# Moving the second attention burst of a fused attention and expert kernel from unit 33 to unit 30

## The chip, the cores and the metric

The kernel runs on the 8 cores of one Trainium2 chip. Every core does the same work on its own 4 of the 32 sequences (1024 tokens), with no exchange between cores. The metric is the device time in microseconds of the slowest core.

## The reference

For every token, the layer-normalised input `xn` goes both into attention over a sliding window and into a mixture of experts, and both results are added to the input:

```python
xn = _layernorm(x)
# attention: 16 heads of width 8, each query sees 64 keys (its own and the 63 before it)
scores = einsum('blhd,blwhd->blwh', q, k_win) * dh ** -0.5
out    = einsum('blwh,blwhd->blhd', softmax(scores, axis=w), v_win) @ Wo.T
# experts: 32 routed ones of width 64 (top 8 by a grouped router) and a shared one of width 128
g = silu(einsum('th,eih->tei', h, w_gate)); u = einsum('th,eih->tei', h, w_up)
routed = einsum('tei,ehi->th', g * u * combine[:, :, None], w_down)
shared = (silu(h @ sh_gate.T) * (h @ sh_up.T)) @ sh_down.T
return x + attention(xn) + routed + shared
```

## The kernel before

**Blocks and units.** A core's 1024 tokens are two blocks of 512. Experts are taken two at a time (width 128), and the shared expert stands last, so there are 17 weight groups and, with two blocks, 34 units, numbered 0 to 33 (even: block 0, odd: block 1; 32 and 33 are the shared expert). The engines run programs written out by hand, each in order, with semaphores between them.

**One unit.** TensorE makes `gate(n)` and `up(n)`, each a product of three float32r matmuls (lines 588 to 590). ScalarE takes the silu (L964), VectorE multiplies it with the up part (`hidden_up`, L1197). Later, for the routed experts, TensorE broadcasts the routing weights into the bank `pC` (`combine_broadcast`, L692) and VectorE multiplies by them (`hidden_weighted`, L1207). ScalarE rounds the result to its high part (`high`, L972), GpSimd makes the low part (`low`, L516), and TensorE multiplies both with the down weights into `pO` (`down`, lines 588 to 590 again). `gate(n)` can start when `hidden_up(n - 2)` has read the bank that it takes.

**The plan.** Lists computed at the top fix which units are weighted (`weighted_at`) and which `down` is done (`down_at`) at each unit. At a unit in `ATT_AT` eight are weighted (or as many as are there) and up to eight downs fit. Otherwise the pace is a row of `PACE`, picked by how many bursts lie behind.

**Attention.** A block's attention has four steps.
1. Value matmuls (`values`, L635 and L638), one call for each half of the block, at the units of `V_AT`. ScalarE copies each result out with four activations (L925).
2. Eight units (from `MAX_FROM`) with two `max_scores` each (L655). VectorE takes the maxima (L1173), and after the last of them four small operations split them (`max_parts`, L1182 to L1185).
3. `max_rows` at the unit of `ROWS_AT`: four transposes (L666), a copy to `MT` by ScalarE (L935), and three DMAs on SyncE's queue (L445) that put the rows under the queries.
4. The burst at the unit of `ATT_AT`: 16 score matmul groups (L746), their exponentials (`exps`, L980), and 8 `weigh` steps (L769), with eight weighted units and some downs between them. The first score group waits for the three DMAs. VectorE divides in three pieces (`normalise`, L1224 to L1230): piece 0 after `weigh` 3, between the sixth and the seventh `hidden_weighted`; pieces 1 and 2 after the last one. `project_out` (L779) follows in two parts, after pieces 1 and 2.

Values, maxima, rows and scores all use the two banks `pF0` and `pF1` in turn: the use number i waits until use i - 2 has been read out. The `weigh` pieces take over the gate and up banks, so the gate after the burst waits for piece 0, the up after it for piece 1, and the gate after that for piece 2. At the very end `finish` (L1238) adds the residual and SyncE stores (L451).

**Order within a burst.** ScalarE runs `exps(k)` for k from 0 to 15 and a `high` behind each odd k. `high(w)` waits for `hidden_weighted(w)`.

Of the kernel before, what the change touches and what calls it, by code (L numbers as in the profile page):

```python
# [9 lines left out]
def attention_and_experts(nc: bass.Bass, x, x_t, w_front, k_init_t, v_init, gate_bias, w_experts, out):  # L10
# [51 lines left out]
    WARM_UP = (13, 2, 3)  # L62


    ATT_AT = {19: 0, 33: 1}
    PARTS_AT = 7
    HIGH_AT = 1
    FIRST_WEIGHTED = 9
# [11 lines left out]
    for n in range(UNITS):  # L80
        if n in ATT_AT:
            count = BURST_WEIGHTED
        elif n < FIRST_WEIGHTED:
            count = 0
        else:
            pace = PACE[sum(n > a for a in ATT_AT)]
            count = pace[n % len(pace)]
        for _ in range(count):
            if wk <= n and wk < UNITS:
                weighted_at[n].append(wk)  # L90
                weighted_step[wk] = n
                wk += 1
        for slot in range(NU if n in ATT_AT else 2):
            if dk not in weighted_step:
                break
            if n in ATT_AT:

# [4 lines left out]
            if slot < ready_at:  # L102
                if n in ATT_AT:
                    down_at[n].append(None)
# [8 lines left out]

    V_AT = {6: (0, 0), 7: (0, 1), 28: (1, 0), 29: (1, 1)}
    ROWS_AT = {8: [("c", 0)], 17: [("m", 0)], 29: [("m", 1)]}
    MAX_FROM = {9: 0, 20: 1}
    MAX_STEP = 2
    MAX_AT = {n + i: (b, MAX_STEP * i, MAX_STEP * (i + 1))  # L120
# [2 lines left out]
    for n in range(UNITS):  # L123
        if n in ROWS_AT:
            beside[n] += ROWS_AT[n]
        if n in V_AT:
            beside[n].append(("v", *V_AT[n]))
        if n in MAX_AT:
            b, k0, k1 = MAX_AT[n]
            beside[n] += [("max", b, k) for k in range(k0, k1)]  # L130
        if n in ATT_AT:
            beside[n] += [("s", ATT_AT[n], k) for k in range(2 * SEQ * NQ)]
# [1202 lines left out]
```

## Time and profile before

| | us |
|---|---|
| three runs | 165.17, 163.83, 175.61 (median 165.17) |
| the profiled execution | 166.07 |
| its span on the slowest core (core 1) | 164.3 |
| spans of the other cores | 159.1 to 162.8 |
| TensorE busy | 138.7 (84%) |
| VectorE busy | 122.1 (74%) |
| ScalarE, GpSimd busy | 95.8 (58%), 87.0 (53%) |

The span is the time from the first to the last instruction of core 1. The page that comes with it gives busy times and the clock granted to TensorE, in tenths of full speed, over 40 slices. The other views are asked for by stretch: the timeline (instructions in order of time, with the idle time before each and what ended it), the chain of work that ended last, and the windows (busy time of each engine in a stretch). PEclk and "clock" are the granted share of 2.4 GHz.

### The profile page before, as it was taken

To read this page: it belongs to the slowest core of one execution; us is meant where nothing else is said; L and a number is where in the kernel's file an instruction comes from. 1 tells how busy PE (TensorE), PEld (TensorE's weight loads), DVE (VectorE), ACT (ScalarE), POOL (GpSimd) and SP (SyncE) were. 2 spreads that over 40 slices of the span, in tenths; PEclk is the share of its full clock that TensorE was granted. 3 is DMA by queue.
4 is the path that set the end of the run, shared out by engine and by line. 5 is a ranking of instruction groups with operands and counts; after the bars stand their busy time and mean duration, and the time that the engine had idled before them with its cause. 6 is when DMAs were issued, how large, how long until landed. Compare 5 with 4: busy or idle time off the path is not lost.

```text
span 164.3 us, 3824 instructions; the slowest of 8 cores (159.1 to 164.3 us)
## 1 busy us (share of the span) xinstructions
PE 138.7 (84%) x1490; PEld 101.9 (62%) x1490; DVE 122.1 (74%) x260; ACT 95.8 (58%) x175; POOL 87.0 (53%) x84
## 2 busy tenths in 40 slices
PE   6585999970399999989399869999999999699981
PEld 6474868740277666756277656667677767477750
DVE  5899999999929977885433986985788344447993
ACT  8973498980075553545868735423352766887830
POOL 8696769980056449339456534163091355366630
PEclk9955799997559999999999987999999999999999
DMA  4910329589999932003002989930010000000003
GB/s 133 240 35 0 96 48 341 88 168 125 126 125 196 393 104 80 4 0 108 0 6 69 128 80 143 129 97 0 0 54 0 0 12 0 4 4 4 2 4 128
DMA packets 17264, 13.44 MB, mean 82 GB/s; under 512 B 6495, under 2 KB 14814, under 8 KB 17246
## 3 DMA queue, kind: packets, MB, share of 16 engines
q1 hardware_dynamic: 16238, 10.64, 36.7%
q10 hardware_dynamic: 1008, 2.56, 5.8%
q8 instruction: 12, 0.20, 0.5%
q14 instruction: 6, 0.05, 0.2%
HBM read 9.27 MB, written 3.77 MB: 79 GB/s over the span
## 4 chain that ended last, share of the span: by engine, by line
PE 50%; DVE 36%; issue 5%; DMA 5%; SPq 1%; POOL 1%; ACT 0%; DVEq 0%
PE pR L588 7%; PE pR L589 6%; PE pR L590 6%; PE pC L692 5%; PE pF L655 5%; PE pO L588 4%; DVE KS L1058 4%; PE pR L769 4%; DVE RD L1229 3%; PE pF L746 3%; PE pO L589 3%; PE pO L590 3%; DVE HID L1207 3%; DMA QS<-MT 2%; DMA X<-x 2%
## 5 line engine op out<-in xcount | busy, mean ns | idle before, releaser
L516 POOL TENSOR_TENSOR HL<-HID,HH 128x512 fp32r<-128x512 f32 x34 | 43.8, 1287 | 49.3 <-ACT HH L972 49.3
L964 ACT ACTIVATE SG<-pR 128x512 f32<-128x512 f32 x28 | 16.7, 598 | 40.0 <-PE pR L590 39.9
L588 PE MATMUL pR<-xh,gu_hi 128*128 128x512 f32 x68 | 32.7, 481 | 8.0 <-DVE HID L1197 7.6
L1197 DVE TENSOR_TENSOR HID<-pR,SG 128x512 f32<-128x512 f32 x28 | 19.2, 690 | 20.0 <-issue 13.1
L1207 DVE TENSOR_TENSOR HID<-HID,pC 128x512 f32<-128x512 f32 x32 | 21.8, 681 | 10.9 <-PE pC L692 10.9
L589 PE MATMUL pR<-xl,gu_hi 128*128 128x512 f32 x68 | 27.7, 407 | 0.0
L590 PE MATMUL pR<-xh,gu_lo 128*128 128x512 f32 x68 | 27.4, 403 | 0.0
L972 ACT ACTIVATE HH<-HID 128x512 fp32r<-128x512 f32 x34 | 21.5, 633 | 9.8 <-DVE HID L1207 4.3
L1173 DVE TENSOR_REDUCE NM<-pF 128x4 f32<-128x512 f32 x32 | 20.5, 684 | 2.6 <-PE pF L655 2.5
L588 PEld LDWEIGHTS pR<-xh,gu_hi 128*128 128x128 f32 x68 | 13.6, 200 | 11.0 <-issue 8.0
L980 ACT ACTIVATE PT<-pF 128x512 f32<-128x512 f32 x32 | 17.3, 594 | 3.0 <-PE pF L746 3.0
L588 PE MATMUL pO<-HH,d_hi 128*128 128x512 f32 x34 | 17.1, 504 | 0.0
L692 PE MATMUL pC<-CTP,SEL 96*128 96x512 bf16 x32 | 12.4, 389 | 5.4 <-DVE HID L1207 5.3
L590 PEld LDWEIGHTS pR<-xh,gu_lo 128*128 128x128 f32 x68 | 13.2, 194 | 3.3
L493 POOL TENSOR_TENSOR gu_lo<-w_raw,gu_hi 128x512 fp32r<-128x512 f32 (+1 forms) x9 | 11.3, 1251 | 6.8 <-ACT gu_hi L865 6.8
L589 PEld LDWEIGHTS pR<-xl,gu_hi 128*128 128x128 f32 x68 | 13.4, 198 | 2.3
L589 PE MATMUL pO<-HL,d_hi 128*128 128x512 f32 x34 | 13.7, 402 | 0.0
L590 PE MATMUL pO<-HH,d_lo 128*128 128x512 f32 x34 | 13.6, 401 | 0.0
L746 PEld LDWEIGHTS pF<-QS,KS 128*128 128x128 bf16 x256 | 9.0, 100 | 5.3 <-issue 5.0
L746 PE MATMUL pF<-QS,KS 128*128 128x64 bf16 x256 | 10.6, 196 | 1.3 <-DMA QS<-MT 1.3
L655 PEld LDWEIGHTS pF<-KS,QS 128*64 128x64 bf16 x256 | 7.8, 112 | 6.1 <-issue 6.1
L769 PE MATMUL pR<-PT,V 128*32 128x64 f32 x512 | 10.9, 228 | 0.0
(140 smaller groups left out, 236.4 us busy)
## 6 DMA issues: line engine op xcount, KB each, us to landing
w_raw<-w_experts ACTq DMA_DIRECT2D x6, 384.0 KB, 4.8
QS<-q_dram SPq DMA_DIRECT2D x4, 384.0 KB, 12.2
KS<-k_dram SPq DMA_DIRECT2D x4, 384.0 KB, 13.9
KS<-k_dram SPq DMA_DIRECT2D x4, 288.0 KB, 12.3
w_raw<-w_experts SPq DMA_DIRECT2D x2, 384.0 KB, 6.6
q_dram<-QP SPq DMA_DIRECT2D x2, 384.0 KB, 5.1
k_dram<-KP SPq DMA_DIRECT2D x2, 384.0 KB, 6.0
X<-x SPq DMA_DIRECT2D x2, 256.0 KB, 3.8
```

Of the source, the lines that this page charges most:

```text
L516: pool.tensor_tensor(HL[:, n % HH_SLOTS, :], HID[:, n % HID_SLOTS, :], HH[:, n % HH_SLOTS, :].bitcast(f32), ALU.subtract).then_inc(s_hl, 1)
L588: nc.tensor.matmul(dst, hi, m_hi, start=start, stop=False)
L589: nc.tensor.matmul(dst, hi, m_lo, start=False, stop=False)
L590: return nc.tensor.matmul(dst, lo, m_hi, start=False, stop=stop)
L692: nc.tensor.matmul(pC[:, :], SEL[:, j * P:(j + 1) * P], CTP[:, b * TB:(b + 1) * TB], start=True, stop=True).then_inc(s_cb, 1)
L746: last = nc.tensor.matmul(dst[:, i * WIN:(i + 1) * WIN], KS[:, w % 2, h, s, (w // 2) * P:(w // 2 + 1) * P], QS[:, h, q0:q0 + WIN], start=T ...
L769: last = nc.tensor.matmul(dst[32 * g:32 * g + 32, cols], V[:, u, v0:v0 + HG * DH], p, start=i % 2 == 0, stop=i % 2 == 1)
L972: nc.scalar.activation(HH[:, n % HH_SLOTS, :], HID[:, n % HID_SLOTS, :], copy).then_inc(s_hh, 1)
L980: nc.scalar.activation(PT[:, k % 4, :], front("s", b, k)[:, :], ACT.Exp).then_inc(used("s", b, k)[0], 1)
L1173: v.tensor_reduce(NM[:, t, hg * HG:(hg + 1) * HG], front("max", b, k)[:, :].rearrange("p (h r) -> p h r", h=HG), AX.X, ALU.max, negate=Tru ...
L1197: v.tensor_tensor(HID[:, n % HID_SLOTS, :], up_bank(n)[:, :], silu_at(n), ALU.mult).then_inc(s_h1, 1)
L1207: v.tensor_tensor(h, h, pC[:, :], ALU.mult).then_inc(s_hid, 1)
```

## The change

The second burst is put at unit 30 and not at unit 33. The two value calls of block 1 go from units 28 and 29 to units 26 and 27, which also hold the last four `max_scores` calls of that block (units 20 to 27, unchanged). The max rows of block 1 go from unit 29 to unit 28.

```diff
-    ATT_AT = {19: 0, 33: 1}
+    ATT_AT = {19: 0, 30: 1}
...
-    V_AT = {6: (0, 0), 7: (0, 1), 28: (1, 0), 29: (1, 1)}
-    ROWS_AT = {8: [("c", 0)], 17: [("m", 0)], 29: [("m", 1)]}
+    V_AT = {6: (0, 0), 7: (0, 1), 26: (1, 0), 27: (1, 1)}
+    ROWS_AT = {8: [("c", 0)], 17: [("m", 0)], 28: [("m", 1)]}
```

In `beside[n]` rows stand first, then values, then maxima. At units 26 and 27 each engine therefore takes the value call and then the two maxima. The plan follows from `ATT_AT`, by its own arithmetic:

```
before: 30 weighted [24] down [22]   31 weighted [25] down [23]   32 weighted [] down []
        33 weighted [26..33] down [24, 25, -, -, 26, 27, 28, 29]   behind the loop: down 30, 31, 32, 33
after:  30 weighted [24..30] down [22, 23, -, -, 24, 25, 26, 27]
        31 weighted [31] down []     32 weighted [32] down []      33 weighted [33] down [28, 29]
        behind the loop: down 30, 31, 32, 33
```

Units up to 29 have the same plan in both. Units 32 and 33 need no routing weight, so weighting them issues no instruction on TensorE or VectorE.

## Rows read from the trace of the kernel before

**Rows 1.** The page: clock granted to TensorE in 40 equal slices, in tenths.
```profile
PEclk9955799997559999999999987999999999999999
```

**Rows 2.** Windows: stretch, length, busy us and instructions by engine, clock, DMA share, GB/s.
```profile
125.00:138.40 13.40, 13.36 (x67) 9.57 (x66) 6.85 (x14) 7.83 (x20) 4.98 (x5) 1.00 0.01 4
```

**Rows 3.** The chain that ended last, from 153 us: start, length, what.
```profile
156.39 1.31 DVE O L1230
...
160.16 0.30 DVE O L1230
...
161.09 0.69 DVE X L1238
```

**Rows 4.** Timeline, values of block 1 at unit 28 and what follows.
```profile
126.05 0.43 PE L635 MATMUL pF<-WF,xnT 128*64 128x128 f32 x2
127.11 0.48 PE L588 MATMUL pO<-HH,d_hi 128*128 128x512 f32 x1
127.45 0.90 ACT L925 ACTIVATE V<-pF 64x128 f32<-64x128 f32 x4 [0.69 <-PE pF L638]
```

**Rows 5.** The chain that ended last: the two max score calls of unit 26.
```profile
120.87 0.57 PE pF L655 x16
```

**Rows 6.** Timeline, from gate 28 through the max rows to the start of burst 1.
```profile
125.27 0.39 PE L588 MATMUL pR<-xh,gu_hi 128*128 128x512 f32 x1
...
126.16 0.60 ACT L964 ACTIVATE SG<-pR 128x512 f32<-128x512 f32 x1 [2.49 <-PE pR L590]
...
130.21 0.58 ACT L935 ACTIVATE MT<-pF 48x512 bf16<-48x512 bf16 x1
...
130.81 1.80 SPq L445 DMA_DIRECT2D QS<-MT  x3
...
131.45 0.40 PE L588 MATMUL pR<-xh,gu_hi 128*128 128x512 f32 x1
...
132.15 0.39 PE L588 MATMUL pO<-HH,d_hi 128*128 128x512 f32 x1
...
138.40 0.64 PE L746 MATMUL pF<-QS,KS 128*128 128x64 bf16 x16
```

**Rows 7.** L445's DMAs: time to landing in block 1; chain, timeline in block 0.
```profile
DMA to landing us min/median/max: 2.1/2.1/2.2
...
74.70 3.83 DMA QS<-MT
...
79.11 0.63 PE L746 MATMUL pF<-QS,KS 128*128 128x64 bf16 x16 [1.26 <-DMA QS<-MT]
```

**Rows 8.** Timeline, burst 1: end of normalise piece 0, last exponentials, last weigh.
```profile
153.47 0.43 DVE L1230 TENSOR_TENSOR O<-O,RD 128x256 f32<-128x256 f32 x1
...
154.12 1.07 ACT L980 ACTIVATE PT<-pF 128x512 f32<-128x512 f32 x2
...
155.38 0.65 PE L769 MATMUL pR<-PT,V 128*32 128x64 f32 x32
```

**Rows 9.** Timeline, end of burst 0: a wait, the last weigh, and gate 21.
```profile
95.96 0.39 PE L692 MATMUL pC<-CTP,SEL 96*128 96x512 bf16 x1 [1.94 <-DVE HID L1207]
...
100.40 0.65 PE L769 MATMUL pR<-PT,V 128*32 128x64 f32 x32
...
104.10 0.48 PE L588 MATMUL pR<-xh,gu_hi 128*128 128x512 f32 x1
```

**Rows 10.** Timeline, the last us: low part, wait of the last projection, stores.
```profile
156.25 1.29 POOL L516 TENSOR_TENSOR HL<-HID,HH 128x512 fp32r<-128x512 f32 x1 [0.67 <-ACT HH L972]
...
160.50 0.49 PE L779 MATMUL pO<-O,WF 128*128 128x128 f32 x2 [0.83 <-DVE O L1230]
```

**Rows 11.** The page, costliest groups: busy us, mean ns of one, idle before.
```profile
L1197 DVE TENSOR_TENSOR HID<-pR,SG 128x512 f32<-128x512 f32 x28 | 19.2, 690 | 20.0 <-issue 13.1
...
L972 ACT ACTIVATE HH<-HID 128x512 fp32r<-128x512 f32 x34 | 21.5, 633 | 9.8 <-DVE HID L1207 4.3
```

**Rows 12.** Windows: the end of burst 0, behind the wait of rows 9.
```profile
94.00:101.00 7.00, 5.06 (x91) 3.60 (x88) 4.99 (x12) 2.69 (x6) 2.30 (x2) 0.76 0.85 109
```

## The prediction, made before the changed kernel was run

> **What bounds the kernel now.** I read the page first. Behind 54 us the granted clock is at its full level in all slices but two, at 94 to 103 us [rows 1], so the stretch that the change touches runs at 2.4 GHz. The windows come next: from 125 us to the second burst TensorE is busy 13.36 of 13.40 us [rows 2]. There it is the bound, and whatever makes it wait goes straight onto the time. Then the chain of waits, for the end: it runs through VectorE's `normalise`, a last piece of `project_out`, `finish` and the store [rows 3]. TensorE waits 0.83 us for VectorE there [rows 10]. One link of that chain is stretched: the multiplication at 156.39 took 1.31 us where the same one at 160.16 took 0.30, while GpSimd's `low` ran from 156.25 to 157.54 [rows 3, 10]. So the exposed end is small. A burst farther forward gives TensorE gates, ups and downs to do behind it, but can't win more than about this; the rest is work put in another order. The question is which waits the new order makes.
>
> **The method.** TensorE's program is replayed from gate 26, up to which both kernels do the same. Work costs what it costs in the rows; a wait is put in where the thing waited for comes later. A product of three matmuls takes 0.70 us (gate 30 at 131.45, down 22 at 132.15 [rows 6]), a `combine_broadcast` a third of it, 0.23.
>
> **Values between maxima.** A value call takes TensorE 1.06 us (126.05 to 127.11), which moves from units 28 and 29 to 26 and 27 and costs nothing by itself. ScalarE reads it from 127.45 to 128.35, that is until 2.30 us behind the start of the call [rows 4]. Today no other use of that bank is close behind. In the new order two max calls follow. Two take 0.57 us [rows 5], so the first, in the other bank, is out 1.35 us behind the start of the call. The second takes the bank of the values, and it can't start before 2.3 plus a hand-over of 0.1. TensorE stands for 1.05 us, and again at unit 27: **+2.1 us**. Behind the waiting call stand down, up and the next gate, and behind these `hidden_up` and silu, so nobody can use the time. The bounds: 0.8 each if ScalarE starts earlier, 1.3 each if the hand-overs are longer. ScalarE is free for it: the silu of 0.60 us fits beside the value matmuls. The `high` behind it comes 0.9 us late, in front of a `down` that is needed two units later.
>
> **The max rows.** The gates before give the time: gate 28 starts at 125.27 today, and now at 125.27 + 2 x 1.06 + 2 x 1.05 = 129.5. Its silu starts 0.9 us later, takes 0.6, the copy to `MT` follows with 0.58 (end 131.5), SyncE issues three DMAs in 1.80 us, the third at about 132.7 [rows 6], and this lands 2.15 us later [rows 7], at 134.9. In block 0, where rows and burst also stand two units apart, the third DMA landed at 78.53 and the scores began at 79.11, 0.58 later [rows 7]. So the first scores can start at 135.4. TensorE would be there at 132.15 + 2.1 = 134.25, as the same work lies before it as before the end of gate 30 today. **+1.2 us** of waiting, and everything in TensorE's queue waits behind it. The start of the burst moves from 138.40 [rows 6] to 135.4 only, where 132.15 was to be had. No other transfer is under way then; in block 0 the third DMA took 3.83 us instead of 2.15 [rows 7], and that is the upper bound of the term: +2.9. The lower is 0.8.
> The Trainium skill, "DMA: Bandwidth & Descriptors", section "Anatomy of one DMA", gives about 2.0 us as a fixed cost of a transfer issued by GpSimd; by it the term would be 1.0 to 1.1. Block 1's rows lie near, block 0's 3.83 us for the same 16 KB does not.
>
> **The burst.** Eight units are weighted at 33 today, but the last two are the shared expert's. At 30 seven are, all routed, so there is one more broadcast, 0.23 us, at step 5. The seventh, unit 30, has a `hidden_weighted`, and this stands behind `normalise` piece 0 on VectorE. That piece ends at 153.90 today [rows 8], now 3.0 earlier, 150.9. Then `hidden_weighted(30)` 0.69 and `high(30)` 0.63 [rows 11] with hand-overs: 152.35. On ScalarE the last two exponentials stand behind this `high`. They took 1.07 us, and the last `weigh` came 0.19 behind [rows 8], so it now starts at 153.6. Undisturbed it would be 155.38 - 3.0 + 0.23 = 152.6. **+1.0 us.** It is zero if the piece is done 1 us earlier, and 1.3 if GpSimd holds VectorE's multiplication up. In block 0 a wait at the same place, for `hidden_weighted` behind piece 0, was 1.94 us on TensorE [rows 9], with eight routed units.
>
> **Behind the burst.** Gate 31 needs piece 0 and starts at once. Up 31 needs piece 1, gate 32 needs piece 2, which needs the last `weigh`. Block 0 shows this price whole: last `weigh` at 100.40, gate 21 at 104.10, 3.70 us [rows 9]. TensorE's own work in it here is `weigh` 0.58, gate 0.70, broadcast and up 0.93, `project_out` about 0.6, together 2.8, so **0.9 us** is waiting. Gate 32 starts at 153.6 + 3.7 = 157.3. If piece 1 is held up as at 156.39 [rows 3], up to 1.0 more; but `low(30)` is over by 153.8 and nothing else is in GpSimd's queue, so I take none.
>
> **The new end.** From gate 32 on TensorE has two gates, two ups and downs 28 to 33: 10 x 0.70 = 7.0. Behind up 33 come 0.69 + 0.63 + 1.29 [rows 10, 11] and four hand-overs of 0.1 before down 33 may start, 3.0 us, against four downs, 2.8: **0.3** of waiting with its rounding. The last product ends at 157.3 + 7.3 + 0.2 = 164.8. `finish` takes 0.69 from 164.9 on, and from its end to the end of the span are 164.3 - 161.78 = 2.5 us, as today [rows 3]. The new span is 168.1.
>
> **The sum.** 168.1 - 164.3 = +3.8 us: waits of 2.1 + 1.2 + 1.0 + 0.9 + 0.3 = 5.5 come in, and 1.7 goes: the 0.83, and gaps in the last stretch, where TensorE now has work in hand. The profiled execution took 166.07, so 169.9 by its own time. It lies 0.5% above the median 165.17; by that, 165.17 x 169.9 / 166.07 = **169.0 us**, 2.3% above.
>
> **Rivals.**
> 1. *As worked out*: 169.0, between 168.1 and 170.0. For it: all waits are fixed by program order. Chance 0.46.
> 2. *The clock falls once more.* Behind the wait of 1.94 us in block 0 the clock was 0.76 over 94 to 101 us [rows 9, 12]: about 3.4 of 7 us at the 1.2 GHz level, worth up to 1.7 us. The new order has waits of 1.05, 1.05, 1.2, the one at the burst's start, 1.0 and 0.9. Against it: behind block 0's wait of 1.26 us [rows 7] the slices stay full [rows 1]. Time 169.0 + 1.6 = 170.6. Chance 0.24. The Trainium skill, "TensorE: Matmul & The Clock Gate", section "A second HAM failure mode: psum-queue depth-cycling", warns that short idle times between groups of matmuls, made by cycling through banks, can make the clock swing; this is the place where it would.
> 3. *Not slower by 2%: the value bank isn't waited for.* If ScalarE has read the values before the second max call wants the bank, 2.1 go away, and the rows come that much earlier too: 169.0 - 2.1 = 166.9. Against it stand the 2.30 us of rows 4. It decides from 0.5 us less waiting on. Chance 0.18, together with mixtures in which other terms fall short by as much.
> 4. *The max rows land late*, with 3.83 us as in block 0 [rows 7]: 170.7. Chance 0.08.
> 5. *No new wait at all*, only the shorter end: 169.0 - 5.5 = 163.5, 1% faster. It would need every queue to be ahead of TensorE, and TensorE is busy all the time there [rows 2], so others have slack; but their order is fixed. Chance 0.04.
>
> **How the numbers follow.** About 2% is what a measurement of this kernel can tell from no change, so the bound lies at 168.5. Rivals 2 and 4 lie above it (0.32), and some 0.3 of the first's 0.46; the rest of it and rival 3 lie within 2%: slower 0.62, same 0.35, faster 0.03. The range of 8 in 10 goes from rival 3's 166.9 to a little above rivals 2 and 4, 171.2. The likeliest case's own is 168.1 to 170.0.
>
> **What would show it.** In the new timeline: an idle time of about 1 us before one of the L655 groups at units 26 and 27, ended by ScalarE's L925. An idle time of about 1.2 us before the first L746 of block 1, ended by the DMA `QS<-MT`. ScalarE's seventh `high` of the burst waiting for L1207. About 0.9 us before gate 32, ended by L1230. And in the chain of waits no `normalise` at the end, but L516 of unit 33 and the down matmuls. It is wrong if the max calls follow the values without a gap, if the rows land before TensorE comes, or if the clock row shows a new low slice behind 120 us.

## The result, and the profile after

The changed kernel takes 169.57 us in the median of its four runs (170.83, 177.69, 168.31, 167.94), the kernel before 164.57 us in the four runs beside it (165.17, 163.83, 175.61, 163.97). The ratio leaves out the runs in the chip's slower state (170.83, 177.69 and 175.61 us), which lift the median of the changed kernel above its other two, and goes by 168.1 against 164.3 us, a difference of 3.8. It is 1.0231, with a 95% interval from 1.012 to 1.0343: slower, by the +2.3% that was forecast (169.0 us). The interval excludes no change, but not less than 2%.

The profiled execution took 170.83 us. Its slowest core, core 7, took 24.0 us from the first scores to the last `weigh` of the first burst and core 0 took 21.3. The granted clock makes the difference, and both kernels do the same there, so I read both kernels on core 0. There the spans are 159.1 and 164.2 us; 1.4 of these 5.1 us lie before unit 26 (115.68 against 117.07), where the programs are the same. The granted clock of the slowest core, as in rows 1:

```profile
PEclk9997559999969999999579969999999999999999
```

From gate 26 on the trace falls into three stages: from the first use of the `pF` banks in unit 26 to the first scores of block 1, from these to the last `weigh`, and from that to the end of the span. Their lengths are the same on all cores to within 0.3 us, but for the second stage of core 4 of the changed kernel (see the clock, below). The windows of these stages, core 0, kernel before (stretch, length, busy us of TensorE, its weight loads, VectorE, ScalarE, GpSimd, then clock, DMA share, GB/s):

```profile
115.68:133.29 17.61, 17.57 (x112) 12.65 (x111) 10.88 (x21) 9.65 (x23) 7.86 (x8) 1.00 0.02 4
133.29:150.27 16.98, 15.46 (x380) 11.66 (x380) 10.36 (x22) 14.07 (x26) 10.07 (x8) 1.00 0.01 3
150.27:159.10 8.83, 4.79 (x49) 3.35 (x48) 6.07 (x12) 2.12 (x3) 1.49 (x2) 1.00 0.17 61
```

And of the changed kernel:

```profile
117.07:131.36 14.29, 12.42 (x86) 8.59 (x86) 8.32 (x16) 6.82 (x19) 4.65 (x5) 1.00 0.02 5
131.36:149.36 18.00, 15.66 (x380) 11.79 (x381) 11.22 (x23) 14.08 (x26) 10.67 (x10) 1.00 0.01 3
149.36:164.20 14.84, 10.87 (x73) 7.65 (x73) 7.46 (x16) 4.94 (x8) 4.12 (x4) 1.00 0.10 37
```

Together 43.42 and 47.13 us: +3.71, where the prediction had +3.8. In the first stage TensorE was idle for 0.04 us before, and now is for 1.87 of 14.29 us. The timeline of the changed kernel on core 0, first stage:

```profile
117.07 0.43 PE L635 MATMUL pF<-WF,xnT 128*64 128x128 f32 x2
...
118.30 0.41 PE L655 MATMUL pF<-KS,QS 128*64 128x128 bf16 x8
118.46 0.90 ACT L925 ACTIVATE V<-pF 64x128 f32<-64x128 f32 x4 [0.69 <-PE pF L638]
...
119.41 0.41 PE L655 MATMUL pF<-KS,QS 128*64 128x128 bf16 x8 [0.70 <-ACT V L925]
119.76 0.50 PE L588 MATMUL pR<-xh,gu_hi 128*128 128x512 f32 x1
...
123.70 0.41 PE L655 MATMUL pF<-KS,QS 128*64 128x128 bf16 x8 [0.70 <-ACT V L925]
...
126.57 0.40 PE L666 MATMUL pF<-identb,NMP 128*48 128x128 bf16 x4
126.90 0.50 PE L588 MATMUL pO<-HH,d_hi 128*128 128x512 f32 x1
...
127.77 1.84 SPq L445 DMA_DIRECT2D QS<-MT  x3
...
130.51 0.39 PE L590 MATMUL pR<-xh,gu_lo 128*128 128x512 f32 x1
...
131.36 0.63 PE L746 MATMUL pF<-QS,KS 128*128 128x64 bf16 x16 [0.46 <-DMA QS<-MT]
```

These answer to rows 4 to 6: the two waits for ScalarE's copies of the values, and the wait for the max rows. The idle time that is shown, 0.70 us, is less than the price. Where nothing waits, matmuls overlap (starts 0.23 us apart, 0.39 to 0.40 us each, as from 127.48 to 127.71 in this trace), and a wait loses the overlap too. From the start of the value call to the product behind the second max call are 2.69 us (117.07 to 119.76, and as much at unit 27). A value call alone took 1.06 and two max calls 0.57 [rows 4, 5], so a unit with values costs 1.06 us, both 2.1. The end of the burst and what follows, which answers to rows 8 and 9:

```profile
146.91 0.68 DVE L1207 TENSOR_TENSOR HID<-HID,pC 128x512 f32<-128x512 f32 x1
...
147.61 0.63 ACT L972 ACTIVATE HH<-HID 128x512 fp32r<-128x512 f32 x1 [1.31 <-DVE HID L1207]
...
148.15 1.06 ACT L980 ACTIVATE PT<-pF 128x512 f32<-128x512 f32 x2
...
149.36 0.65 PE L769 MATMUL pR<-PT,V 128*32 128x64 f32 x32 [0.82 <-ACT PT L980]
149.87 0.29 DVE L1230 TENSOR_TENSOR O<-O,RD 128x128 f32<-128x128 f32 x1
...
150.25 0.29 DVE L1224 COPY RD<-pR 128x128 f32<-128x128 f32 x1
...
153.19 0.49 PE L779 MATMUL pO<-O,WF 128*128 128x128 f32 x2 [0.72 <-DVE O L1230]
153.44 0.48 PE L588 MATMUL pR<-xh,gu_hi 128*128 128x512 f32 x1
```

The seventh `high` of the burst waits 1.31 us for `hidden_weighted(30)`, the last exponentials stand behind it, and the last `weigh` behind these. Piece 2 (150.25) starts right behind piece 1 (done at 150.16) and ends 0.3 us before gate 32. The chain that ended last no longer ends in `normalise` [rows 3], but in `high`, `low` (the second `low` in a row starts at 158.67) and the down matmuls:

```profile
156.57 0.64 ACT HH L972
...
157.28 1.30 POOL HL L516
...
158.67 1.34 POOLq L136
...
160.05 0.50 PE pO L588
```

### The profile page after: what moved, and what is told of

Its sections match the earlier page's. It is cut to its first block, busy times and chain, and to the rows that moved or that the text cites. A ratio compares the mean times of both kernels' runs of the same rounds, so it can differ in the third digit from the quotient of the medians.

```text
span 169.0 us, 3825 instructions; the slowest of 8 cores (161.8 to 169.0 us)
## 1 busy us (share of the span) xinstructions
PE 142.2 (84%) x1490; PEld 104.3 (62%) x1490; DVE 116.9 (69%) x260; ACT 95.5 (57%) x175; POOL 86.6 (51%) x84
## 3 DMA queue, kind: packets, MB, share of 16 engines
HBM read 9.27 MB, written 3.77 MB: 77 GB/s over the span
## 4 chain that ended last, share of the span: by engine, by line
PE 46%; DMA 15%; DVE 13%; ACT 7%; issue 6%; POOL 6%; SPq 4%; POOLq 1%; DVEq 0%; ACTq 0%
DMA KS<-k_dram 8%; PE pR L588 5%; PE pC L692 5%; PE pR L589 5%; PE pR L590 5%; PE pF L655 4%; PE pO L588 4%; PE pR L769 4%; PE pF L746 4%; DMA QS<-MT 4%; ACT SEL L949 3%; DVE RD L1229 3%; DVE HID L1207 3%; PE pO L589 3%; PE pO L590 3%
## 5 line engine op out<-in xcount | busy, mean ns | idle before, releaser
L964 ACT ACTIVATE SG<-pR 128x512 f32<-128x512 f32 x28 | 16.7, 596 | 40.0 <-PE pR L590 40.0
L588 PE MATMUL pO<-HH,d_hi 128*128 128x512 f32 x34 | 18.2, 534 | 0.1
L692 PE MATMUL pC<-CTP,SEL 96*128 96x512 bf16 x32 | 13.3, 416 | 5.3 <-DVE HID L1207 5.2
L655 PE MATMUL pF<-KS,QS 128*64 128x128 bf16 x256 | 11.0, 228 | 5.4 <-DMA KS<-k_dram 4.0
L655 PEld LDWEIGHTS pF<-KS,QS 128*64 128x64 bf16 x256 | 8.1, 113 | 11.1 <-issue 9.1
L590 PE MATMUL pO<-HH,d_lo 128*128 128x512 f32 x34 | 14.1, 415 | 0.0
L493 POOL TENSOR_TENSOR gu_lo<-w_raw,gu_hi 128x512 fp32r<-128x512 f32 (+1 forms) x9 | 11.9, 1325 | 3.9 <-ACT gu_hi L865 3.9
L746 PEld LDWEIGHTS pF<-QS,KS 128*128 128x128 bf16 x256 | 9.8, 105 | 6.4 <-issue 6.0
L746 PE MATMUL pF<-QS,KS 128*128 128x64 bf16 x256 | 11.5, 202 | 1.5 <-DMA QS<-MT 1.5
```

What stands on the lines that cost most here:

```text
L588: nc.tensor.matmul(dst, hi, m_hi, start=start, stop=False)
L590: return nc.tensor.matmul(dst, lo, m_hi, start=False, stop=stop)
L655: last = nc.tensor.matmul(dst[half * WIN:(half + 1) * WIN, i * P:(i + 1) * P], QS[:, h, q0:q0 + WIN], KS[:, half, h, s, c * P:(c + 1) * P] ...
L692: nc.tensor.matmul(pC[:, :], SEL[:, j * P:(j + 1) * P], CTP[:, b * TB:(b + 1) * TB], start=True, stop=True).then_inc(s_cb, 1)
L746: last = nc.tensor.matmul(dst[:, i * WIN:(i + 1) * WIN], KS[:, w % 2, h, s, (w // 2) * P:(w // 2 + 1) * P], QS[:, h, q0:q0 + WIN], start=T ...
```

## The experiments

The ratios are to the kernel before, with their 95% intervals. The stages are those of one core's trace (core 0; for e8 core 5).

| kernel | stage 1 | stage 2 | stage 3 | sum | ratio |
|---|---|---|---|---|---|
| before | 17.61 | 16.98 | 8.83 | 43.42 | |
| changed | 14.29 | 18.00 | 14.84 | 47.13 | 1.0231 |
| e2 values at 28, 29 | 11.36 | 18.01 | 14.82 | 44.19 | 1.0015 |
| e3 burst at 33 | 19.92 | 16.98 | 8.86 | 45.76 | 1.0111 |
| e4 high last | 14.30 | 17.10 | 15.90 | 47.30 | 1.0161 |
| e5 no reciprocal | 14.29 | 17.10 | 14.54 | 45.93 | 1.0201 |
| e6 one row DMA | 14.47 | 17.99 | 14.94 | 47.40 | 1.0246 |
| e7 before, piece 0 first | 17.59 | 17.00 | 9.08 | 43.67 | 0.9996 |
| e8 values behind | 13.54 | 17.99 | 14.85 | 46.38 | 1.0199 |
| e9 before, weighted first | 17.60 | 16.01 | 8.87 | 42.48 | 0.9805 |
| e10 changed, weighted first | 14.29 | 16.72 | 15.09 | 46.10 | 1.0031 |

**e2: values left at 28 and 29**

```diff
-    V_AT = {6: (0, 0), 7: (0, 1), 26: (1, 0), 27: (1, 1)}
+    V_AT = {6: (0, 0), 7: (0, 1), 28: (1, 0), 29: (1, 1)}
```

> The changed kernel, with the values of block 1 left at units 28 and 29 as in the kernel before; burst at 30, rows at 28. Theory: both value waits go (2.0 us) and TensorE has 2 us of value matmuls to do while the max rows travel, so the wait of 0.6 us before the first scores goes too: 2.6 us faster than the changed kernel, about +0.7% on the kernel before. Rival (values close to the burst make a new wait, as the last value call is read by ScalarE just before its exponentials): a wait of 0.5 to 1 us at the first exponentials or the first weigh, and half of the gain lost.

Ratio 1.0015 (0.9951 to 1.0078). Stage 1 falls by 2.93 us and TensorE is busy in all of it. The windows of its three stages:

```profile
119.51:130.87 11.36, 11.36 (x85) 8.10 (x85) 7.61 (x16) 6.03 (x16) 4.18 (x4) 1.00 0.03 7
130.87:148.88 18.01, 15.66 (x382) 11.81 (x382) 11.46 (x24) 14.76 (x29) 11.13 (x10) 1.00 0.01 3
148.88:163.70 14.82, 10.90 (x73) 7.64 (x73) 7.45 (x16) 4.93 (x8) 4.11 (x4) 1.00 0.10 37
```

The expected 2.6 us were 2.9, and the burst and the end are unchanged, so the rival's wait did not come. The burst's move, with the rows at 28, costs 44.19 - 43.42 = 0.77 us in these stages; the other 2.94 are the price of the values at units 26 and 27, and of the wait for the rows, which is gone too.

**e3: only the values and rows, burst at 33**

```diff
-    ATT_AT = {19: 0, 30: 1}
+    ATT_AT = {19: 0, 33: 1}
```

> Only a part of the change: values at units 26 and 27 and rows at 28, but the burst at 33 as before. Theory: the two value waits alone are left, with the same idle times of 0.8 us ended by L925: +2.0 us on the kernel before (+1.2%), no wait for the rows, and the burst and the end as before. Rival (the value waits cost nothing by themselves, the burst's place is all): +0%.

Ratio 1.0111 (1.0045 to 1.0177). Stage 1 grows by 19.92 - 17.61 = 2.31 us, and the two other stages are those of the kernel before. Both L655 groups show the same 0.70 us ended by L925. What is left of e2's 2.93 is 0.62 us for the wait for the rows. That 2.31, 0.62 and 0.77 add up to the whole follows from how they were taken, as differences of the same sums, and proves nothing. But the timelines give two of them by another way. The value waits are 2.1 us, as read above. In the changed kernel the first scores start 0.85 us behind the start of the matmul before them (130.51 to 131.36), in e2 0.24 (130.63 to 130.87): 0.61 us for the rows. The 0.2 us of e3 that are left go, most likely, with the rows' four transposes. These ran among the value matmuls of unit 29 before, and now stand alone and take 0.33 us (126.57 to 126.90).

**e1 and e8: values behind the maxima**

```diff
-        if n in V_AT:
-            beside[n].append(("v", *V_AT[n]))
         if n in MAX_AT:
...
+        if n in V_AT:
+            beside[n].append(("v", *V_AT[n]))
```

> The changed kernel, with the value call of units 26 and 27 put behind the two max calls of its unit and not in front of them. Theory (bank waits at the values cost about 1 us each): no idle time before an L655 group that ScalarE's L925 ended, first scores of block 1 about 2 us nearer to gate 26, and the whole 2 us (1.2%) faster than the changed kernel, so about +1% on the kernel before. Rival (the wait was absorbed by slack later on, the first scores being tied to another chain): the idle time goes but the wait before the first scores grows by as much, and the time stays at the changed kernel's +2.3%.

> The kernel of e1 again (value calls of units 26 and 27 behind the max calls), for its trace, as the first profile was disturbed. Expected as before: no idle time ended by L925 before an L655 group, 2.0 to 2.3 us faster than the changed kernel, +1% on the kernel before; if the first scores' wait grows instead, no gain.

The ratios are 1.0141 (0.9995 to 1.0287) and 1.0199 (1.0122 to 1.0276). The profiled execution of e1 took 426.62 us and says nothing on the order; e8's shows stage 1 shorter by 0.75 us only. The wait by L925 is gone, but another has come in its place (timeline, core 5):

```profile
119.42 0.64 PE L655 MATMUL pF<-KS,QS 128*64 128x128 bf16 x16
120.09 1.28 DVE L1173 TENSOR_REDUCE NM<-pF 128x4 f32<-128x512 f32 x2
...
120.83 0.43 PE L635 MATMUL pF<-WF,xnT 128*64 128x128 f32 x2 [0.77 <-DVE NM L1173]
```

Here the values need the bank of the first max call, which VectorE reads until about 120.7. At unit 27 it is 0.57 us. Both my expectations missed this: here three uses of the two banks in a row make TensorE wait in either order; only the reader differs. So the place of the values within the unit sets a part of the price only; that the unit holds three uses sets the rest.

**e6: the max rows in one DMA**

```diff
-                for a in range(3):
-                    sp.dma_start(QS[M_ROW + a:M_ROW + a + 1, :, :],
-                                 MT[a * H:(a + 1) * H, :]).then_inc(s_mr, 16)
+                sp.dma_start(QS[M_ROW:M_ROW + 3, :, :],
+                             MT[:, :]).then_inc(s_mr, 16)
```

> The changed kernel with the max rows in one DMA instead of three. Theory (the first scores wait for the third DMA, issued 1.2 us behind the first): landing 1.0 to 1.2 us earlier, the idle time of 0.5 us before the first L746 of block 1 goes, 0.6 us faster. Rival (the single DMA has three times the bytes and takes longer to land, 3 us and more): the wait stays. The first burst, where the wait was 0.4 to 1.3 us, should win about as much.

Ratio 1.0246 (1.0135 to 1.0358). The rival was right: the wait is 0.65 us, not shorter than 0.46.

```profile
126.30 0.73 SPq L444 DMA_DIRECT2D QS<-MT  x1
...
130.07 0.62 PE L745 MATMUL pF<-QS,KS 128*128 128x64 bf16 x16 [0.65 <-DMA QS<-MT]
```

From the issue to the first scores are 3.77 us with one DMA of 48 KB, and 3.59 us with three of 16 KB each (127.77 to 131.36). The first burst's wait, too, stays within what it was: 0.87 us on core 0, 0.6 to 1.2 on all cores, where the kernel before has 0.7 to 1.3.

**e4: the seventh high behind the last exponentials**

```diff
-                        if k % 2 == 1 and highs:
+                        if k % 2 == 1 and highs and not (n == 30 and k == 13):
```

> The changed kernel, with the seventh high of the burst (unit 30) behind the last exponentials on ScalarE and not in front of them. If the wait of the last weigh (0.8 us) and that before gate 32 (0.7 us) are two prices, as my prediction summed them, the time falls by 0.8 to 1.0 us. If both are one wait, for VectorE's chain piece 0, hidden_weighted(30), piece 1, piece 2, then the last weigh comes 0.8 us earlier, but piece 2 still starts right behind piece 1 and the idle time before gate 32 grows by 0.6 to 0.8: the time falls by 0.2 us at most.

Ratio 1.0161 (0.9992 to 1.033), and in the trace no gain at all. The last `weigh` comes 0.9 us sooner after the first scores (17.10 against 18.00), but gate 32 starts 22.05 us after them (152.75 - 130.70), as against 22.08 in the changed kernel (153.44 - 131.36). VectorE's timeline, and at its end two rows of TensorE's, the second part of `project_out` and gate 32:

```profile
145.74 0.57 DVE L1230 TENSOR_TENSOR O<-O,RD 128x256 f32<-128x256 f32 x1
146.24 0.68 DVE L1207 TENSOR_TENSOR HID<-HID,pC 128x512 f32<-128x512 f32 x1
146.83 0.28 DVE L1224 COPY RD<-pR 128x128 f32<-128x128 f32 x1
...
149.21 0.29 DVE L1230 TENSOR_TENSOR O<-O,RD 128x128 f32<-128x128 f32 x1
149.59 0.29 DVE L1224 COPY RD<-pR 128x128 f32<-128x128 f32 x1
...
152.51 0.49 PE L779 MATMUL pO<-O,WF 128*128 128x128 f32 x2 [1.28 <-DVE O L1230]
152.75 0.48 PE L588 MATMUL pR<-xh,gu_hi 128*128 128x512 f32 x1
```

The last `weigh` is over at 148.45 here, and piece 2 starts at 149.59 all the same, behind piece 1. The two waits that the prediction summed are one wait, for this chain. Of the 0.8 us, 0.56 come back before the second part of `project_out` (idle time 1.28 instead of 0.72 us). The rest comes back before up 31, which waits for piece 1: it starts 0.45 us behind its broadcast (149.20, 149.65), and in the changed kernel 0.04 (150.75, 150.79).

**e5: the chain shortened**

```diff
-                link(v.reciprocal(rd, rd))
+                if (b, piece) != (1, 0):
+                    link(v.reciprocal(rd, rd))
```

> The changed kernel without the reciprocal of piece 0 of the second burst (1.75 us of VectorE; that piece of block 1 is then multiplied by the sum instead of its inverse, so this part of the output is another). Theory (the wait of 0.8 us before the last weigh and that of 0.7 us before the second part of project_out are one wait for VectorE's chain): both idle times go, the last weigh comes 0.8 us earlier and gate 32 about 1.5 us earlier, and the kernel ends 1.4 to 1.5 us earlier. Rival (the wait of the last weigh hangs on that chain, the one behind it on the last weigh and piece 2 alone): 0.8 us.

Ratio 1.0201 (1.014 to 1.0263). In the trace the sum falls by 47.13 - 45.93 = 1.2 us, and the second part of `project_out` starts 20.56 us after the first scores instead of 21.83: 1.27 us earlier. That is more than the 0.8 that the rival allowed, and less than the 1.4 to 1.5 expected, since 0.33 us of idle time stay behind the last `weigh` and piece 2:

```profile
147.92 0.49 PE L779 MATMUL pO<-O,WF 128*128 128x128 f32 x2 [0.33 <-DVE O L1231]
```

With e4 this shows the chain as the cause, in the traces. The times can't tell it, as the intervals of 1.0201 and 1.0231 overlap. In the profiled execution the gain is hidden: on core 6, the slowest, the burst took 18.54 and not 17.10 us (see the clock, below).

**e7: the kernel before, with its end rearranged**

```diff
-                        if k % 2 == 1 and highs:
+                        if k % 2 == 1 and highs and not (n == 33 and k >= 11):
...
+                    if n == 33:
+                        while highs:
+                            high(highs.pop(0))
...
-                    if n in ATT_AT and i == BURST_WEIGHTED - 3:
+                    if n in ATT_AT and i == BURST_WEIGHTED - (3 if n == 19 else 4):
```

> The kernel before (burst at 33), with piece 0 of the second burst one hidden_weighted earlier on VectorE (behind the fifth, not the sixth) and the last three highs of the burst behind ScalarE's last exponentials. Theory (the end of the kernel before is set by VectorE's chain piece 0, 1, 2, which starts 1 us later than weigh 3 allows and is held up 1 us by GpSimd): piece 2 starts right behind the last weigh, 1.6 us earlier, and the time falls by 1.0 to 1.6 us (-0.8%). Rival (the last downs, whose low parts now come later, become the end): no gain, and the last instructions of TensorE are downs that wait for L516.

Ratio 0.9996 (0.9957 to 1.0036); the rival was right. The wait for `normalise` is gone, but the last downs now wait for GpSimd, whose three low parts run in a row because the highs come late:

```profile
156.83 0.50 PE L588 MATMUL pO<-HH,d_hi 128*128 128x512 f32 x1 [0.33 <-POOL HL L516]
158.06 0.50 PE L588 MATMUL pO<-HH,d_hi 128*128 128x512 f32 x1 [0.27 <-POOL HL L516]
```

**e9: a wait that all kernels share**

Every kernel up to here shows 1.52 us of idle TensorE at the start of the burst. VectorE's queue has `hidden_up` of the burst's unit in front of the first `hidden_weighted`, which could start 1.3 us earlier.

```diff
+                if n in ATT_AT:
+                    hidden_weighted(weighted_at[n][0])
                 if n >= EARLY:
                     hidden_up(n)
                 for i, w in enumerate(weighted_at[n]):
-                    hidden_weighted(w)
+                    if i > 0 or n not in ATT_AT:
+                        hidden_weighted(w)
```

> The kernel before, with one edit on VectorE in both bursts: the burst's first hidden_weighted stands in front of hidden_up of that unit and not behind it. All kernels so far show 1.52 us of idle TensorE at the start of burst 1 before the second combine_broadcast, which waits for that hidden_weighted, which waits in VectorE's queue for hidden_up, which waits for up. Theory (order alone makes this wait): the 1.52 us go in burst 1, first scores to last weigh falls from 16.98 us to 15.5 to 15.8, the same in burst 0, and the kernel ends 2 to 2.8 us earlier (-1.5%). Rival (the first exponentials, whose table load comes first, become the wait): less than 0.5 us a burst.

Ratio 0.9805 (0.9748 to 0.9862): faster than the kernel before, by about 2%, and the best of all. The idle time falls from 1.52 to 0.24 us (timeline, core 0):

```profile
131.39 0.69 DVE L1207 TENSOR_TENSOR HID<-HID,pC 128x512 f32<-128x512 f32 x1 [0.72 <-PE pC L692]
...
132.07 0.69 DVE L1197 TENSOR_TENSOR HID<-pR,SG 128x512 f32<-128x512 f32 x1
132.22 0.38 PE L692 MATMUL pC<-CTP,SEL 96*128 96x512 bf16 x1 [0.24 <-DVE HID L1207]
```

Stage 2 falls by 0.97 us, less than expected: the second score groups come 1.24 us sooner, but the first `weigh`, which needs the exponentials, only 0.98. The first burst falls from 21.3 us on most cores to 20.0, and to between 18.5 and 18.9 on three of the eight. On these the clock stays full behind the wait of 1.94 us [rows 9]. From there to the last `weigh` core 1 takes 2.98 us at a granted clock of 1.00, and core 0 4.42 us at 0.63, so the granted clock makes the other 1.5 us.

**e10 and e12: the same on the changed kernel**

> The same edit on the changed kernel. Theory: 2 to 2.8 us faster than the changed kernel, so about +0.7% on the kernel before; the waits behind L925 and QS<-MT stay as they are. Besides, if the run of three idle times close together (rows, burst start, values) is what lets the clock fall in the second burst of some cores (19.5 us from first scores to last weigh and not 18.0, in 8 of 40 cores with the burst at 30 behind a wait for the rows, and in none of 32 cores without one), no core should show the longer burst now. Rival: the wait for the rows alone is enough, and one or two cores of eight show a burst longer by 1.5 us.

> The kernel of e10 once more, for eight more cores: e10 showed no core with a longer second burst, where kernels with the burst at 30 behind the wait for the rows and the 1.52 us at the burst's start showed 8 in 40. If the wait for the rows alone were enough at that rate, eight cores without one would come up 1 time in 6, sixteen 1 time in 35. Theory: again 16.7 us from first scores to last weigh on all eight cores. Rival: 18.2 us on one or two.

Ratio 1.0031 (0.9989 to 1.0073), against 1.0231 without the edit; e12, the same kernel, took 166.2 us. Stage 2 is 16.7 us on all 16 cores of the two profiles. The waits behind L925 and the rows are unchanged.

**e11: piece 0 of the first burst later**

The edit is on e9: `BURST_WEIGHTED - (2 if n == 19 else 3)`.

> The kernel of e9, with piece 0 of the first burst one hidden_weighted later on VectorE (behind the seventh and not the sixth). Theory: the wait of 1.9 us in the first burst before the eighth combine_broadcast goes, and with it the fall of the clock behind it (up to 1.7 us); 1 to 2.5 us faster than e9. Rival (VectorE's chain of the three pieces sets gate 21, as it sets gate 32 in the changed kernel): piece 2 ends later, gate 21 waits by what the broadcast no longer does, and only the clock is won, or nothing.

Ratio 0.9877 (0.983 to 0.9923), so no gain over e9. The burst does what was expected, 16.6 us on every core, with no wait of 1.94 us and no low clock. But TensorE is then ahead of the transfers that bring block 1's keys, which neither theory had named. On core 0 it waits 2.39 us for them, on the others 1.2 to 2.2:

```profile
96.31 0.64 PE L655 MATMUL pF<-KS,QS 128*64 128x128 bf16 x16 [2.39 <-DMA KS<-k_dram]
```

The rival's chain shows too: on four of the eight cores `project_out` then waits 0.8 to 1.1 us for L1230, as in the first burst of no core of e9. How much of the lost gain is due to which wait is not shown.

**The clock in the second burst.** In the kernels with a wait for the rows and the 1.52 us behind it (changed, e4, e5, e6, e8), 8 of 40 cores took 1.4 to 1.5 us longer from the first scores to the last `weigh`. In the kernels without the wait for the rows (before, e2, e3, e7; of these only e2 has the burst at 30) none of 32 did, and of the 16 cores of e10 and e12, with the wait for the rows but without the 1.52 us, none. One of the eight is core 4 of the changed kernel, timeline and window:

```profile
134.69 0.58 PE L692 MATMUL pC<-CTP,SEL 96*128 96x512 bf16 x1 [1.52 <-DVE HID L1207]
134.72 0.98 PE L588 MATMUL pO<-HH,d_hi 128*128 128x512 f32 x1
...
138.28 0.58 PE L588 MATMUL pO<-HH,d_hi 128*128 128x512 f32 x1
...
131.60:151.10 19.50, 17.13 (x380) 12.87 (x381) 11.21 (x23) 14.09 (x27) 10.73 (x10) 0.91 0.01 3
134.70:138.20 3.50, 3.50 (x52) 2.64 (x52) 0.69 (x1) 1.66 (x4) 1.28 (x1) 0.53 0.02 5
```

From 134.7 to 138.2 the granted clock is 0.53, the 1.2 GHz level for nearly all of it. As the metric is the slowest of eight cores, one core in five is often enough to show in it: in e4, e5, e6 and in e8 the slowest core was such a core. The counts go with both idle times together as the cause; 0 of 16 would come up about one time in 35 at a rate of 8 in 40.

The first burst, the same in all kernels up to e8 but for e6's DMA, gives more counts. It too has a wait for the rows (0.6 to 1.6 us) and then the 1.52 us, and 11 of 72 cores take 1.5 to 2.8 us longer up to the wait of 1.94 us. One of them is core 7 of the kernel before, over the 3.5 us behind its 1.52:

```profile
76.76:80.26 3.50, 3.49 (x52) 2.66 (x52) 0.69 (x1) 1.67 (x4) 1.28 (x1) 0.52 0.01 2
```

Of the 32 cores of e9 to e12, where the 1.52 us are gone from the first burst, none does. But e9 to e12 all ran on a chip on which e1 to e8 did not, so a difference between chips is not excluded. The cause stays likely and not shown.

## Why the prediction was right, and where it missed

- **What bounds the kernel.** Right. Stage 1 of the kernel before is TensorE busy in 17.57 of 17.61 us, and every wait put into it came out in the time.
- **Values between maxima, +2.1 us.** Right in place, releaser and size: 1.06 us a unit, 2.1 together, in the timeline, and 2.3 in e3, which has the moved transposes too. What I had left out is that the price is for three uses of two banks, not for ScalarE's copy alone, as e8 showed.
- **Max rows, +1.2 us.** The mechanism was right, the size was twice too large: 0.62 us. The term that was mis-sized is the 0.58 us from landing to first scores. The third DMA started at about 129.0 and landed 2.2 later, at 131.2, as forecast from gate 28, but the scores came 0.13 us behind it, not 0.58. That was read on core 1 of block 0 [rows 7] and did not carry over, and it was not the rule there: on core 6 of the same trace the third DMA landed at 75.99 and the scores began at 76.13. Besides, TensorE came 0.2 us later than forecast: it was free 4.96 us behind gate 28 (125.78 to 130.74), not 4.75.
- **Last `weigh`, +1.0, and before gate 32, +0.9.** Both waits are there, 0.82 and 0.72 us of idle time. The step that failed is the second: the 3.70 us of block 0 were taken as a price of its own behind the last `weigh`. In truth VectorE's chain sets gate 32, so the time from last `weigh` to gate 32 is 4.08 us, and taking the first wait away wins nothing (e4).
- **The new end, +0.3 us.** Right in size (down 33 starts 0.2 us after TensorE is free), but the chain is another: `high(32)` waits for down 28, and the low parts of 32 and 33 follow in a row on GpSimd. I had only followed the chain from up 33.
- **The sum.** 47.3 us were forecast for the three stages (14.6, 18.2, 14.5), 47.13 measured (14.29, 18.00, 14.84): the rows term too large by 0.6, the time from the last `weigh` to gate 32 too small by 0.4 (4.08 us, not 3.7). That these nearly cancel is luck, and a part of the hit.
- **The rivals.** *The clock falls once more* did happen, on one core of the profiled execution and on 8 of 40 of its kind, with the 1.5 us forecast; with 0.24 the chance was fair for a core, but low for the slowest of eight. The Trainium skill, "TensorE: Matmul & The Clock Gate", section "A second HAM failure mode: psum-queue depth-cycling", says of another kernel that frequent short idle times between groups of matmuls make the clock swing. The traces here agree in so far as the clock fell behind idle times of 0.4 to 0.6 and 1.52 us on those 8 cores; that the cycling through banks made it fall, no run here shows. *Value bank not waited for* and *rows land late* did not come (2.2 us to landing). *No new wait at all* is refuted by the traces.

## What to carry to other kernels

Work moved forward to shorten an end brings its inputs forward with it, and these are the cost: of 3.7 us, 2.1 were values put between other users of a two-bank pair, 0.6 rows that now had too little time to travel, some 0.2 the rows' transposes, and only 0.8 the burst itself. Before two waits are summed, ask whether one chain ends both: take one away and look whether the instruction behind the second moves. And look at the order within one engine's queue first: one instruction put in front of another that waits longer won about 2%, where no change of the plan tried here won anything.

## What I had not expected of the hardware

One DMA of 48 KB in place of three of 16 KB saved nothing: 3.77 against 3.59 us from issue to first scores. And short idle times of TensorE, 0.4 to 0.6 and 1.52 us with 1.55 us of work between them, were followed on 8 of 40 cores by a stretch at the lower clock (a granted clock of 0.53 for 3.5 us on the one shown), while the same 1.52 us without the first never were, on 32 cores.
